# Waiting for the mixed input chunk by chunk: a finer wait ahead of one matmul group on eight cores

### What is the reference?

```python
def ffn(x, W_r, W_k, W_v, mu_r, mu_k):          # x: layer norm of the residual stream
    x_prev = concatenate([zeros, x[:, :-1, :]], axis=1)
    xr = mu_r * x + (1.0 - mu_r) * x_prev
    xk = mu_k * x + (1.0 - mu_k) * x_prev       # <- the mixed input of this case
    r = sigmoid(xr @ W_r.T)
    k_act = square(relu(xk @ W_k.T))            # <- the matmuls of this case
    return r * (k_act @ W_v.T)
...
x = x + attn(layernorm(x))       # 16 heads, softmax over 2048 keys
x = x + ffn(layernorm(x))        # x: (16, 2048, 1024)
```

### Which lines change?

The tensor engine used to wait, ahead of every group of L800, for the copy at L782, the last instruction of the mix. Now the count of VectorE's semaphore behind each chunk's last instruction is kept, and the matmul on a chunk waits for that chunk's count alone. Every instruction and its order on every engine stays. In the second to eighth group all eight waits are skipped, since their counts have been reached.

```diff
                 yield 6
+                kready = [0] * NCH
                 for cc in range(NCH):
...
-                    w.op("vector",
-                         lambda e, dd0=dd0, cc=cc: e.scalar_tensor_tensor(
-                             ar6[:, cc * 512: cc * 512 + 1],
-                             ar1[:, dd0:dd0 + 1], muk_sb[:, cc:cc + 1],
-                             prevc[:, cc:cc + 1], op0=OP.mult, op1=OP.add),
-                         inc="v_dn")
+                    kready[cc] = w.op("vector",
+                                      lambda e, dd0=dd0, cc=cc: e.scalar_tensor_tensor(
+                                          ar6[:, cc * 512: cc * 512 + 1],
+                                          ar1[:, dd0:dd0 + 1], muk_sb[:, cc:cc + 1],
+                                          prevc[:, cc:cc + 1], op0=OP.mult, op1=OP.add),
+                                      inc="v_dn")
                     if cc % 2 == 1:
                         yield 4
                 mixv = w.op("vector", lambda e: e.tensor_copy(
...
                     w.wait("tensor", f"g_w{slot}", slot_loads[slot])
-                    w.wait("tensor", "v_dn", mixv)
                     wait_pacc("tensor", pa)
                     mmk = None
                     for cc in range(NCH):
+                        w.wait("tensor", "v_dn", kready[cc])
                         mmk = w.op("tensor",
```

### What does the profiler show before the change?

The page is one execution under the profiler, slowest core; times in us unless marked ns, Lnnn a source line. Parts: engine busy times, 40 slices in busy tenths (PEclk is TensorE's granted clock), DMA queues, the critical chain, the costliest instruction groups (busy, mean ns, idle before and its releaser), DMA issues.

```text
span 2386.2 us, 22318 instructions; the slowest of 8 cores (2361.6 to 2386.2 us)
## 1 busy us (share of the span) xinstructions
PE 1441.2 (60%) x5984; PEld 460.7 (19%) x5984; DVE 769.0 (32%) x1500; ACT 1254.2 (53%) x2369; POOL 96.4 (4%) x184
## 2 busy tenths in 40 slices
PE   2566776656666665665257666665667476746635
PEld 0122221112211121221012222211212121212212
DVE  1711111341243125322862111125312521262371
ACT  0165557777776776100012666578677686842002
POOL 0000000000000000000000000000000000000000
PEclk9667777878877897877579677787889687969968
DMA  6011111323332342447025011122325133415614
GB/s 99 9 18 19 18 18 27 71 36 80 67 66 40 75 79 55 88 88 141 0 40 115 14 18 18 18 40 58 57 63 99 30 62 73 96 24 113 123 30 89
DMA packets 46905, 135.82 MB, mean 57 GB/s; under 512 B 5680, under 2 KB 5808, under 8 KB 46784
## 3 DMA queue, kind: packets, MB, share of 16 engines
q0 software_dynamic: 27456, 100.67, 25.5%
q1 hardware_dynamic: 19328, 33.72, 4.5%
HBM read 218.26 MB, written 16.78 MB: 98 GB/s over the span
## 4 chain that ended last, share of the span: by engine, by line
PE 44%; issue 18%; DVE 17%; DMA 11%; ACT 9%; DVEq 1%; ACTq 1%; POOL 0%; SPq 0%; POOLq 0%
PE sg L488 11%; PE pacc L396 10%; ACT e_scr L506 6%; PE pacc L839 6%; PE pacc L583 6%; PE pacc L800 5%; DMA xr_stage<-x_cm 5%; DMA wbuf<-wpk 3%; DMA qb<-x_cm 3%; PE pacc L851 2%; PE pacc L632 2%; DVE ar L767 2%; DVE ar L753 2%; DVE ar L722 1%; DVE ln L266 1%
## 5 line engine op out<-in xcount | busy, mean ns | idle before, releaser
L506 ACT ACTIVATE e_scr<-sg 128x1024 bf16<-128x1024 f32 x1024 | 1036.4, 1021 | 318.3 <-PE sg L488 317.8
L488 PE MATMUL sg<-kb,qb 64*128 64x512 bf16 x2048 | 399.0, 473 | 443.8 <-ACT e_scr L506 443.8
L396 PE MATMUL pacc<-ln,wbuf 128*128 128x512 bf16 x1024 | 238.0, 397 | 12.3 <-DVE qb L439 6.5
L839 PE MATMUL pacc<-ar,wbuf 128*128 128x512 bf16 x512 | 157.8, 464 | 102.7 <-ACT e_scr L506 52.7
L488 PEld LDWEIGHTS sg<-kb,qb 64*128 64x128 bf16 x2048 | 70.4, 98 | 741.0 <-issue 741.0
L800 PE MATMUL pacc<-ar,wbuf 128*128 128x512 bf16 x512 | 138.9, 426 | 115.0 <-DVE prevc L782 100.4
L506 ACT ACTIVATION_READ_ACCUMULATOR e_scr<-sg 128x1 f32 x1024 | 205.5, 201 | 0.0
L863 ACT ACTIVATE rt_scr<-pacc 128x512 f32<-128x512 f32 x64 | 38.4, 599 | 279.1 <-PE pacc L839 279.1
L159 POOL DMA_DIRECT2D wbuf<-wpk x176 | 93.2, 531 | 2268.0 <-PE sg L488 858.5
L851 PE MATMUL pacc<-ar,wbuf 128*128 128x512 bf16 x512 | 143.0, 430 | 37.7 <-DMA wbuf<-wpk 37.7
L583 PE MATMUL pacc<-ln,wbuf 128*128 128x512 bf16 x512 | 135.8, 413 | 37.6 <-DVE opt L611 35.8
(11 more groups left out here) (78 smaller groups left out, 1060.5 us busy)
## 6 DMA issues: line engine op xcount, KB each, us to landing
wbuf<-wpk POOLq DMA_DIRECT2D x176, 512.0 KB, 5.9
xr_stage<-x_cm SPq DMA_DIRECT2D x64, 256.0 KB, 5.8
out_cm<-out_stage SPq DMA_DIRECT2D x64, 256.0 KB, 4.1
qb<-x_cm POOLq DMA_DIRECT2D x4, 2048.0 KB, 26.8
ident_sb<-ident_in SPq DMA_DIRECT2D x1, 64.0 KB, 3.0
ones_sb<-ones_in SPq DMA_DIRECT2D x1, 32.0 KB, 1.8
indic_sb<-indic_in SPq DMA_DIRECT2D x1, 32.0 KB, 6.0
bqkv_sb<-bqkv SPq DMA_DIRECT2D x1, 12.0 KB, 11.2
```

What stands on the lines that cost most here:

```text
L396: lambda e, gq=gq, dcl=dcl, cc=cc, tt=tt, half=half: e.matmul(PA(half), wtile(gq, dcl, cc), ln[:, cc * 2048 + tt * 512: cc * 2048 + (tt + ...
L488: lambda e, p=p, lc=lc, mh=mh, n=n, r0=r0, g=g: e.matmul(sgs[g][:, n * 512:(n + 1) * 512], qb[r0:r0 + 64, p * 2048 + lc * 128: p * 2048 + ...
L506: lambda e, ab=ab, col=col, g=g, zt=zt: e.activation(e_scr[:, ab * 1024:(ab + 1) * 1024], sgs[g][:, :], AF.Exp, scale=float(SCALE), accum_ ...
L839: lambda e, gqr=gqr, dcl=dcl, cc=cc, pfr=pfr: e.matmul(PA(pfr), wtile(gqr, dcl, cc), ar1[:, 12288 + cc * 512: 12288 + (cc + 1) * 512], sta ...
```

### How fast was the old version?

| what | value |
|---|---|
| time, median of 2 runs | 2378.11 us (2372.71 to 2383.51) |
| profiled execution, its own time | 2387.78 us |
| its span, slowest core (6) | 2386.2 us |
| spans of the eight cores | 2361.6 to 2386.2 us |
| granted TensorE clock, mean of the slowest core | 0.793 |
| PE busy (matmul) | 1441.2 us, 60% |
| ACT busy | 1254.2 us, 53% |
| DVE busy | 769.0 us, 32% |
| chain that ended last | PE 44%, issue 18%, DVE 17%, DMA 11%, ACT 9% |
| PE L800, x512 | 138.9 us busy, mean 426 ns, 115.0 us idle before |
| ACT L506, x1024 | 1036.4 us busy, 318.3 us idle before, for PE L488 317.8 |

### What happened to the run time?

Run time stayed within half a per cent, down by 0.39%.

| | before | after |
|---|---|---|
| median time | 2387.02 us (35 runs) | 2376.44 us (36 runs) |
| ratio, after to before | | 0.9961, 95% interval 0.9945 to 0.9976 |
| mean span of the eight cores, profiled execution | 2375.1 us | 2359.6 us |
| slowest core, profiled execution | 2386.2 us (core 6) | 2378.2 us (core 2) |
| ACT L506, idle before, for PE L488 | 317.8 us | 311.1 us |

The change makes the kernel 0.39% faster, 9.3 us of 2387.02 (0.0039 x 2387.02), between 5.7 and 13.1 us by the interval. Two runs of the kernel before were at hand when the forecast was made; with 35 its median is 2387.02 us, and not 2378.11 us. The medians are those of all runs, while the ratio leaves out the slow ones, in which the cores of one die had a lower clock; without these the medians are about 2385 and 2374 us.

The account below looks back on a forecast made before the run. The prediction took VectorE to bound the kernel ahead of the W_k matmuls. About 27 us gained, less the clock's 1.7 us per block, leaves 14 us; a few better blocks make 17 us: 2361 us, between 2345 and 2376 us.

Parts of the forecast that it names:

- the base: Time of the kernel before, from which the forecast took 17 us: 2378.11 us, median of two runs.
- TensorE's wait for the mix is on the path in all eight blocks: Ahead of the W_k matmuls: TensorE stands 100.4 us in all, once per block, and ScalarE starves with it.
- the first group ends 3.4 us sooner: First W_k group: only its eighth matmul left behind the last chunk; 3.4 us per block, 27 us over eight, 1.1%.
- the clock gives back 1.7 us per block: Second W_k group: pays 3.57 - 1.90 = 1.7 us per block if thin matmuls under the mix don't raise the clock.
- The forecast's price: Second W_k group: cost of the low clock, 3.57 - 1.90 = 1.7 us per block.
- a few blocks better: W_k stage: mostly 14 us over eight blocks, with a few blocks gaining more, making 17 us.
- the case held likeliest: W_k stage: second group pays for the clock, leaving 1.7 us per block, 14 us over eight.
- The way to the other side: Behind the thin stretch: clock low for two more groups, costing 5.1 us against 3.4 us gained; 14 us slower, 2392 us.

### Why was the prediction wrong in its time and right in its mechanism?

The W_k product of a block is eight groups of eight matmuls, and VectorE takes each finished group out of PSUM with an instruction called its eviction here. The main cause of the measured gain: in seven of eight blocks seven of the first group's eight matmuls no longer stand behind VectorE's mix, so the first eviction starts 0.84 us behind the last chunk instead of 4.0 to 4.5 us, 23.1 us in all. Nearly half of that, 10.9 us, is given back, since TensorE reaches the second group with its clock still low. 12.2 us are left at the eighth eviction, the end of the W_k stage, mean over the cores of the profiled execution, and the timed runs show 9.3 us (5.7 to 13.1).

The forecast was 2361 us, between 2345 and 2376 us; measured were 2376.44 us, 15.3 us above 2361.1 (2378.11 - 17). Of these, 8.9 us are the base and 6.4 us the gain, which was 10.6 us between the medians and not 17 us. The steps one by one:

- That TensorE's wait for the mix is on the path in all eight blocks: right in seven. In block 3, the last of the first sequence, the first eviction comes 11.36 us behind the last chunk both before and after, and the eighth 0.11 us later. There VectorE, which has to make that eviction, first works off the next sequence's layer norm. TensorE waited there too, 7.57 us before, but that wait did not set when the eviction came. In the kernel after, core 2, the group ends near 1177.5 (1176.90 + 0.59) and is evicted at 1188.12, with no idle time of VectorE ahead of it:

```profile
1176.90 0.59 PE L801 MATMUL pacc<-ar,wbuf 128*128 128x512 bf16 x1 [1.39 <-DVE ar L776]
...
1187.77 0.43 DVE L340 CAST mb_bf<-xr_stage 128x512 bf16<-128x512 f32 x1
1188.12 0.68 DVE L812 TENSOR_SCALAR var_s<-pacc 128x512 f32<-128x512 f32 x1
```

- That the first group ends 3.4 us sooner, since a chunk comes every 1.96 us and a slow matmul takes 0.45 us: right. It was 3.2 to 3.6 us. A kernel in which the whole group waits for the last chunk, and no longer for the copy behind it, had 2.5 us of the 23.1 us; the other 20.6 us are the matmuls under the mix.
- That the clock gives back 1.7 us per block: right, as a mechanism and nearly in size. 23.1 - 12.2 = 10.9 us over seven blocks are 1.6 us each. With 12 unused matmuls per block in TensorE's idle time under the mix, and all else of the change kept, the second group ran at the high clock in most blocks and the eighth evictions came 26.3 us sooner in sum instead of 12.2. With 19 unused matmuls per block but the whole first group behind the mix, as before the change, they came 13.7 us sooner, and the ratio was 0.9945 (0.9924 to 0.9965). The forecast's price was taken from one block's first and third group (3.57 and 1.90 us); the second group of that block took 3.02 us before the change and 3.60 us after it, so in that block the bill was already shared between two groups. The Trainium skill, "TensorE: Matmul & The Clock Gate", section "Part 1: The HAM clock gate", gives 426.7 ns from start to start for a 512-column bf16 matmul at 1.2 GHz and 215.7 ns at 2.4 GHz; the traces agree, 3.4 us and 1.73 us for eight are 0.43 and 0.22 us each.
- That "a few blocks better" bring the gain to 17 us: this term was too large. In the case held likeliest, with the second group paying for the clock and 1.7 us kept per block, the bare sum was 14 us for eight blocks, 12 us for seven, and 12.2 us were measured at the end of the W_k stage. No block kept the full 3.4 us in the mean of the cores; the best, the second of the first sequence, kept 2.23 us. The 3 us added for better blocks did not come.
- The step that put the time outside the range was the base. The forecast took 17 us off 2378.11 us, the median of two runs that spanned 10.8 us, one of them the fastest of the later 35. The 35 runs have 2387.02 us, 8.9 us more, as much as the whole gain. The range, 2345 to 2376 us, treated that base as known, and the measured 2376.44 us lies 0.44 us above it; 17 us off the later base would have been 2370 us, and the measured gain off the assumed base 2367.5 us, both inside the range. On which side of the bound the time fell is chance: 0.44 us is far less than the 3.7 us to either side that the interval of the gain leaves open. That the forecast stood 8.9 us too low by its base is what failed.
- The way to the other side, a clock low for two more groups behind the thin stretch (2392 us), did not happen: in the last block of the second sequence the second eviction came 3.41 us behind the first, the next two 2.55 and 1.73 us behind the one before, so the second group paid 1.7 us, the third 0.8 us and the fourth nothing.

What stays open: how much of the clock's share a kernel can win back. With the change kept and the idle time filled, 26.3 us were gained at the end of the W_k stage, but the eight cores' mean span over the timed runs fell by 17.9 us (with the change alone 10.7 us), and the slowest core's ratio, 0.994 (0.9905 to 0.9975), is not told apart from that of the change alone. What takes the difference behind the W_k stage was not looked into.

### What carries over to other kernels?

When work is pulled forward under a wait as a trickle, count twice: what leaves the path, and what the engine's clock will be behind the wait. If the first dense group behind the wait paid for the rise of the clock, the next one can inherit that bill; here nearly half of the gain went with it. And a change worth 0.4% can't be placed by a base of two runs: state the forecast as a difference, and let the range hold the scatter of the base.

### What did the runs show of the hardware?

In the last block of the changed kernel, six matmuls in 12 us of mix (six weight loads, five matmul records, 2.92 us busy) went with a granted clock of 0.50 for the whole stretch, so the thin work bought no clock. With three unused matmuls more behind each of four chunks in the same block it stood at 1.00 before the last chunk, and stayed there with TensorE busy for 1.86 of 3.70 us in this stretch of the kernel with the change and the filling (columns: stretch, its us, busy us and count for PE, PEld, DVE, ACT and POOL, granted clock, DMA share, GB/s):

```profile
2278.00:2281.70 3.70, 1.86 (x8) 0.51 (x6) 3.19 (x8) 0.00 (x0) 0.00 (x0) 1.00 0.00 0
```

In blocks with attention it did not always hold: in the first block of core 1 it fell again behind the first group, between score matmuls, and the second group took 2.99 us, hardly less than the 3.02 us of the kernel before in this block (L810 is the W_k matmul here):

```profile
499.81 2.99 PE L810 MATMUL pacc<-ar,wbuf 128*128 128x512 bf16 x8
...
503.27 1.90 PE L810 MATMUL pacc<-ar,wbuf 128*128 128x512 bf16 x8
```

What I had not expected is that work whose results nobody reads pays: 19 unused matmuls per block, with no real one moved, made the kernel 0.55% faster (0.35 to 0.76% by the interval).
